# Graph attention and a clipped state scan on eight cores: fourteen zero matmuls and eight weight pieces at the opening, and outer products shared out anew among three engines

## The chip, the cores and the metric

The kernel runs on all 8 cores of one Trainium2 chip. Each core takes 2 of the 16 batch elements and works alone: no core waits for another. The metric is the device time in microseconds of the slowest core, as the median of several runs. Smaller is better.

The engines go by the profile's names: PE is TensorE (PEld its weight loads), DVE is VectorE, ACT is ScalarE, POOL is GpSimd, SP is SyncE, which here only issues transfers. Each engine runs its own instructions in the order in which the program gives them, and waits on semaphores for the others.

## What is computed

Two residual layers on `x` (16 x 128 x 128). The first is a graph attention of four steps with five edge types (0 is no edge), the second a selective state scan whose state is clipped at every step:

```python
q_base = elu(lin(q_encoding, w_qin, b_qin))
for t in range(4):
    cmd = lin(q_base, w_qt[t], b_qt[t])
    pl, pc = lin(x_loc, w_pl, b_pl), lin(xc, w_pc, b_pc)
    x_joint = concat([x_loc, xc, pl * pc])
    q, k, v = lin(x_joint, w_q), lin(x_joint, w_k) * lin(cmd, w_pk), lin(x_joint, w_v) * lin(cmd, w_pv)
    edge_score = sum over types i of where(adj == i, (q @ w1_i)[:, :, None] + (k @ w2_i)[:, None, :], 0)
    prob = softmax(where(adj > 0, leaky(edge_score), -9e15))
    x_ctx = lin(concat([xc, prob @ v]), w_mu, b_mu)
x = x + lin(concat([x_loc, x_ctx]), w_cb, b_cb)

xr, gate = split(x @ W_in.T);  xc = silu(causal_conv4(xr + cond) + b_conv)
xn = layernorm(xc) * ln_g + ln_b
Bm, Cm, dt = split(xn @ W_xproj.T)
Ad = 1 - tanh(A_log) * 0.01 * tanh(dt @ W_dt.T + b_dt)
Bd = Bm * minimum(norm(xn), 1)
h = clip(h * Ad + Bd * xn, -10, 10)      # 128 steps, 16 states x 256 channels
x = x + ((sum over states of Cm * h) + D * xn) * silu(gate) @ W_out.T
```

## The kernel before

The program has no tiling framework: each engine's order is written out by hand in one block per engine, and everything between engines goes through named semaphores. There are three stages.

**Opening.** SyncE loads the weights `W` in seven pieces (`W_CUTS`, `load_w`), with the row vectors `ROWS` ahead of the last; ScalarE issues the smaller loads (mask row, `XT`, `ADJ`, `BITS`, `SMALL`, `W16`). TensorE begins with eight matmuls on a zero tile (`stay_warm(WARM[0], 1)`), then runs small matmuls on the question vector, with a few zero matmuls between (`WARM`): question, mask product, `cmd`, `pk`/`pv`, folds of the query and key weights, and the product `PL`. VectorE's order has `masks(0)`, which reads `ADJ`, ahead of `cmd`.

**Attention loop.** Eight slots (four steps, two elements, in turn). For slot n TensorE runs `third_part`, `score_rows`, `value_part`, then `scores`, `context` of the slot before, `values`, and `mask_scores(n + 1)`. VectorE runs `joint`, `both_sides`, `edges`, `leaky`, `row_maximum`. For slot 0, `mask_scores(0)` stands ahead of the loop; `masks(1)` stands behind `joint(0)`.

**Middle and scans.** For each element b a chain of small steps makes the scan's inputs: `convolve`, silu (`XS`), statistics, `projections`, `normed` (`XN`), step size `th`, `inverse_decay` (`ia`), running products `inv`, its three bfloat16 parts (`first_part`, `left_over`, `second_part`, `all_parts` into `Y3`), the input weights `BT`, the scaled triangle `TRI`, and `first_states`. Element 0's silu is made from a tanh and a product; element 1's and both gates use the Silu function, for which ScalarE loads another table.

The clipped scan is then cut into 16 units of 4 channel groups (`UNITS`, 8 for each element). Unit u needs:

- an outer product `E` of `XN` and `BT` (`outer`, 128 x 512). VectorE makes units 1, 2, 8, 9, 10, GpSimd 0 and 3 to 7, ScalarE 11 to 15 (`e_engine`);
- `upper(u)` on TensorE: eight matmul instructions with `TRI` and one with `Y3` into one of four banks; ScalarE's `upper` copies the bank to `HI`; TensorE's `lower(u)` adds the other bound to the bank;
- `scan(u)` on VectorE: one scan over bank and `HI` into `V` (`NV` = 4 buffers);
- `weighted(u)` on GpSimd, `V` times `CR` into `HI` (the last one on VectorE), and `collect(u)` on TensorE, which sums over states.

TensorE's order is `upper(u)`, `lower(u - 1)`, the side steps of `side[u]`, `collect(u - 4)`. The side steps prepare element 1 and the linear part of the output (`skip_part`, `add_linear`, which needs `MT` from VectorE's `causal`). VectorE's order puts element 1's preparation and its own outer products between the scans. GpSimd's order has all its outer products ahead of `weighted(0)`. At the end come `gate`, `project_out` and `result`, and SyncE stores the output.

Matmuls are in fp32, which the profile shows as two PE and two PEld instructions for each `mm`.

## Time and profile before

| | us |
|---|---|
| median of the runs | 114.94 (114.67 to 115.65) |
| the profiled execution | 114.21 |
| its span on the slowest core (core 2) | 112.4 |
| spans of the other cores | 109.7 to 112.2 |

| engine | busy, us | share of span |
|---|---|---|
| PE | 98.0 | 87% |
| PEld | 72.5 | 65% |
| DVE | 71.9 | 64% |
| ACT | 36.3 | 32% |
| POOL | 36.4 | 32% |

The page is of core 2. Its busy times are those of one execution; a busy PE includes pipelined matmuls whose ends are modelled. In the chain of waits each piece of time is put down to the work that was waited for. In a timeline a row's idle time, in brackets, is that of its engine just before it, with what ended it; rows with xN merge N instructions that follow on each other.

### The profile page before, as it was taken

The page shows a single profiled execution, that of the slowest core. Times are in us where ns is not written, and L with a number is a line of the kernel's source. Part 1 is how long each engine was busy: PE and PEld are TensorE (multiplying, and loading weights), DVE is VectorE, ACT ScalarE, POOL GpSimd, SP SyncE. Part 2 cuts the span into 40 slices and gives each one's busy share as a digit, 9 for nine tenths or more (in the row PEclk, how much of TensorE's full clock was granted, in tenths as well). Part 3 has the DMA queues.
Part 4 walks back from the last instruction along what each step waited for, and adds up shares of the span by engine and source line. Part 5 has one row for each costly group of instructions (what it writes and reads, how often), then busy time and mean ns, then how long its engine had stood idle before and what let it go on. Part 6 is the DMA issues. An engine that isn't in the chain of part 4 may idle for free.

```text
span 112.4 us, 1975 instructions; the slowest of 8 cores (109.7 to 112.4 us)
## 1 busy us (share of the span) xinstructions
PE 98.0 (87%) x733; PEld 72.5 (65%) x733; DVE 71.9 (64%) x190; ACT 36.3 (32%) x104; POOL 36.4 (32%) x54
## 2 busy tenths in 40 slices
PE   6996999799999999999989979934959994999961
PEld 2543897678878879786867648823736672675631
DVE  5402431768769778765637788989097996176781
ACT  5030001233433332422674035600252984123200
POOL 2000101000192000000204924299942786247640
PEclk9999999999999999999999999998599999999998
DMA  3799950000000000000000000000000000000001
GB/s 42 147 258 290 296 208 13 0 6 3 0 0 0 6 3 0 0 0 6 0 0 0 0 0 0 6 3 0 0 0 0 0 9 0 0 0 0 0 6 47
DMA packets 1948, 3.79 MB, mean 34 GB/s; under 512 B 241, under 2 KB 1154, under 8 KB 1938
## 3 DMA queue, kind: packets, MB, share of 16 engines
q1 hardware_dynamic: 1440, 3.21, 10.6%
q10 hardware_dynamic: 498, 0.44, 1.2%
q8 instruction: 6, 0.10, 0.3%
q14 instruction: 4, 0.03, 0.1%
HBM read 3.52 MB, written 0.13 MB: 33 GB/s over the span
## 4 chain that ended last, share of the span: by engine, by line
PE 67%; DVE 11%; DMA 8%; issue 6%; POOL 3%; ACT 2%; ACTq 0%; DVEq 0%; POOLq 0%
PE banks L300 65%; DMA ADJ<-adj 8%; DVE V L989 2%; POOL E L274 2%; DVE ES L760 1%; DVE TRI L680 1%; POOL HI L279 1%; DVE UCUT L680 1%; PE banks L399 1%; DVE HI L279 1%; ACT L1071 1%; PE banks L493 1%; DVE NM L680 1%; DVE E L274 1%; ACT JUNK L1071 0%
## 5 line engine op out<-in xcount | busy, mean ns | idle before, releaser
L989 DVE TENSOR_TENSOR_SCAN V<-banks,HI 128x512 f32<-128x512 f32 x16 | 19.2, 1212 | 7.2 <-PE banks L300 7.2
L279 POOL TENSOR_TENSOR HI<-V,CR 128x512 f32<-128x512 f32 x15 | 19.7, 1323 | 11.2 <-DVE V L989 11.1
L300 PE MATMUL banks<-TRI,E 128*128 128x128 f32 x128 | 19.2, 295 | 0.2 <-DVE E L274 0.2
L300 PEld LDWEIGHTS banks<-TRI,E 128*128 128x128 f32 x128 | 16.5, 200 | 3.1 <-issue 2.7
L1071 ACT ACTIVATE HI<-banks 128x508 f32<-128x508 f32 x16 | 9.5, 594 | 26.4 <-PE banks L300 26.3
L300 PE MATMUL banks<-idle 128*128 128x512 bf16 x25 | 10.0, 547 | 1.0 <-DVE idle L685 1.0
L300 PE MATMUL banks<-HI,W 128*32 128x128 f32 x128 | 6.7, 286 | 4.4 <-POOL HI L279 4.3
L300 PE MATMUL banks<-Y,BITS 128*128 128x512 bf16 x32 | 10.2, 395 | 0.1
L760 DVE TENSOR_REDUCE ES<-banks 128x128 f32<-128x512 f32 x8 | 5.5, 691 | 6.0 <-PE banks L300 6.0
L300 PE MATMUL banks<-XC,W 128*128 128x128 f32 x44 | 9.3, 294 | 0.0
L1237 POOL TENSOR_TENSOR root<-root_of,consts 128x1 f32<-128x1 f32 x2 | 1.1, 563 | 23.2 <-DVE root_of L680 23.2
L300 PEld LDWEIGHTS banks<-HI,W 128*32 128x32 f32 x128 | 2.6, 108 | 8.3 <-POOL HI L279 4.7
L300 PEld LDWEIGHTS banks<-XC,W 128*128 128x128 f32 x44 | 6.9, 198 | 0.1
L274 POOL TENSOR_TENSOR E<-XN,BT 128x512 f32<-128x512 f32 (+1 forms) x7 | 6.5, 942 | 1.6 <-DVE BT L677 1.6
L1071 ACT ACTIVATE PT<-banks 128x128 f32<-128x128 f32 x8 | 2.2, 278 | 12.1 <-PE banks L399 12.1
L300 PEld LDWEIGHTS banks<-idle 128*128 128x128 bf16 x25 | 3.0, 135 | 4.6 <-issue 2.9
L1071 ACT ACTIVATE E<-XN,BT 128x160 f32<-128x160 f32 x16 | 5.5, 416 | 0.0
L300 PE MATMUL banks<-XT,W 128*128 128x128 f32 (+1 forms) x22 | 5.1, 314 | 0.0
L683 DVE SCALAR_TENSOR_TENSOR PP<-banks,W,PL 128x128 f32<-128x128 f32 x8 | 2.8, 350 | 3.0 <-PE banks L300 2.9
L1071 ACT ACTIVATE VT<-banks,pvb,pv 128x128 f32<-128x128 f32 x8 | 3.6, 453 | 3.1 <-PE banks L300 3.1
L1071 ACT ACTIVATE EX<-EL,nmax 128x128 f32<-128x128 f32 x8 | 3.2, 402 | 3.5 <-DVE nmax L769 3.5
L1216 POOL TENSOR_SCALAR nA<-nA 128x16 f32<-128x16 f32 x1 | 0.3, 287 | 12.4 <-ACT nA L1071 12.4
(180 smaller groups left out, 190.5 us busy)
## 6 DMA issues: line engine op xcount, KB each, us to landing
ROWS<-rows SPq DMA_DIRECT2D x1, 912.0 KB, 11.4
W<-w SPq DMA_DIRECT2D x2, 384.0 KB, 7.1
W<-w SPq DMA_DIRECT2D x1, 512.0 KB, 11.3
W<-w SPq DMA_DIRECT2D x1, 320.0 KB, 10.1
W<-w SPq DMA_DIRECT2D x1, 288.0 KB, 9.8
XT<-xT ACTq DMA_DIRECT2D x1, 128.0 KB, 6.2
ADJ<-adj ACTq DMA_DIRECT2D x1, 128.0 KB, 8.5
W<-w SPq DMA_DIRECT2D x1, 128.0 KB, 9.1
```

What stands on the lines that cost most here:

```text
L274: return e.tensor_tensor(E[:, u, first * P:(first + groups) * P].rearrange("p (g n c) -> p g n c", n=NST, c=CG), x4, b4, ALU.mult)
L279: return e.tensor_tensor(HI[:, u, :].rearrange("p (g t) -> p g t", g=GU), V[:, u % NV, :].rearrange("p (g t) -> p g t", g=GU), CR[:, u // ...
L300: return nc.tensor.matmul(o, a, b, start=start, stop=stop, **k)
L399: nc.tensor.transpose(bank[U_BANK[n % B]][:, TP], PR[:, n, :], ident).then_inc(s["p_turned"], 1)
L493: x = nc.tensor.transpose(bank[4 + b][:, c * S:(c + 1) * S], XS[:, b, c * P:(c + 1) * P], ident)
L680: return nc.vector.tensor_scalar(o, a, s1, s2, op0) if op1 is None else nc.vector.tensor_scalar(o, a, s1, s2, op0, op1)
L683: return nc.vector.scalar_tensor_tensor(out=o, in0=a, scalar=sc, in1=b, op0=op0, op1=op1)
L760: nc.vector.tensor_reduce(ES[:, n, :], banks[:, 0:TYPES, cols(n % B)].rearrange("p k j -> p j k"), AX.X, ALU.max).then_inc(s["es_ready"], 1)
L989: nc.vector.tensor_tensor_scan(V[:, u % NV, :], bank[u % NBANKS], HI[:, u, :], 0.0, ALU.max, ALU.min).then_inc(s["v_ready"], 1)
L1071: return nc.scalar.activation(o, i, f, bias=bias, scale=scale, **k)
L1216: ts(nA[:, 1, :], nA[:, 0, :], -0.01, None, ALU.mult).then_inc(s["na_ready"], 1)
L1237: tt(root[:, 0, b:b + 1], root_of[:, 0, b:b + 1], consts[:, 3:4], ALU.pow).then_inc(s["norm_root"], 1)
```

## The change

Two halves come together.

*Opening.* The weights are cut into eight pieces: the old second piece (`wqt`, `wpk`, `wpv`) becomes two. `WARM` goes from (8, 3, 2, 2, 2, 8) to (8, 6, 2, 3, 2, 2): fourteen zero matmuls stand ahead of `cmd`, and two in place of eight ahead of the first unit. The mask product moves behind the `cmd` matmuls. `BITS` and `ADJ` are issued behind the exponential of the question, `BITS` first. VectorE runs `masks(0)` behind `joint(0)`, `masks(1)` behind `row_maximum(0)`, `pick` behind the key fold and three memsets behind `row_maximum(1)`. TensorE runs `mask_scores(0)` behind slot 0's value parts.

*Middle and scans.* Both silus and both gates are made from tanh, with a product on VectorE (`silu_product`, `silu_gate`; the missing factors go into `XS_GAIN` and into the 0.5 of `gate`). `first_part`, `second_part` and `running_sums` go from VectorE to ScalarE; `rest` and the reciprocal of `growth` are kept in PSUM; `first_states` reads its operands from PSUM. `TRI` is no longer needed by `first_factors`: ScalarE's `first_inputs` scales instead. VectorE makes the outer products of units 0, 8, 9, 10, GpSimd 1 to 4 (behind `rest_ready` of element 0) and 11, ScalarE 5 to 7 and 12 to 15. `NV` is 6. The scan's banks are turned by two (`scan_bank`). `collect` runs in batches at sides 7, 8, 11 and 15 and at the end, `project_out(0)` at side 13.

The diff, cut to its core:

```diff
-XS_GAIN = (2, 1)
+XS_GAIN = (2, 2)
-NV = 4
-WARM = (8, 3, 2, 2, 2, 8)
-ACT_UNITS = 11
+NV = 6
+WARM = (8, 6, 2, 3, 2, 2)
+ACT_RUNS = ((5, 8), (12, 16))
-W_CUTS = [0] + [AT[name][0] for name in ("wqt", "wq", "wpl", "wv", "wmun", "winx")] + [WIDE]
+W_CUTS = [0] + [AT[name][0] for name in ("wqt", "wpk", "wq", "wpl", "wv", "wmun", "winx")] + [WIDE]
...
-            return "dve" if u in (1, 2, 8, 9, 10) else "pool"
+            return "dve" if u in (0, 8, 9, 10) else "pool"
...
+        def rest(b):
+            return bank[4 + b][0:IROWS, 256:256 + S]
+        def scan_bank(u):
+            return bank[(u + 2) % NBANKS]
...
             mm(bank[6][:, 0:B], w("wqin"), w("qenc")).then_inc(s["question_product"], 1)
-            pe.wait_ge(s["consts_ready"], 1)
-            pe.wait_ge(s["mask_loaded"], 16)
-            mm(bank[0][:, 0:TOK], consts[0:1, 0:1].broadcast_to((1, P)), MROW[:]).then_inc(s["mask_product"], 1)
             stay_warm(WARM[1], 1)
...
             x.then_inc(s["cmd_product"], 1)
+            pe.wait_ge(s["consts_ready"], 1)
+            pe.wait_ge(s["mask_loaded"], 16)
+            mm(bank[0][:, 0:TOK], consts[0:1, 0:1].broadcast_to((1, P)), MROW[:]).then_inc(s["mask_product"], 1)
             stay_warm(WARM[2], 1)
+            pe.wait_ge(s["w2_loaded"], 16)
...
                 third_part(n)
                 if n == 0:
+                    stay_warm(WARM[4], 1)
                     pe.wait_ge(s["arep_ready"], 2)
...
-            stay_warm(WARM[4], 1)
-            mask_scores(0)
             for n in range(SLOTS - 1):
                 rows_and_values(n)
+                if n == 0:
+                    mask_scores(0)
...
-            condition(1)
             turn(last)
             kept_context(last)
+            condition(1)
+            context(last)
             turn_convolved(0)
-            context(last)
             gate(0)
             project(0)
             convolve(1)
-            turn_convolved(1)
+            turn_decay(0)
+            first_inputs(0)
             gate(1)
-            first_inputs(0)
-            turn_decay(0)
             first_inputs_everywhere(0)
-            project(1)
             turn_products(0)
-            stay_warm(WARM[5], 3)
+            stay_warm(WARM[5], 2)
             first_factors(0)
...
-            side = {0: lambda: rows_of_bc(0), 1: lambda: (weights_everywhere(0), linear_part(0)),
-                    4: lambda: (skip_part(0), add_linear(0), first_inputs(1), turn_decay(1)),
-                    5: lambda: (first_inputs_everywhere(1), turn_products(1)), 6: lambda: first_factors(1),
-                    7: lambda: rows_of_bc(1), 8: lambda: (weights_everywhere(1), linear_part(1)), 10: lambda: (skip_part(1), add_linear(1))}
+            side = {0: lambda: turn_convolved(1), 1: lambda: (project(1), rows_of_bc(0)), 2: lambda: (weights_everywhere(0), linear_part(0), first_inputs(1)),
+                    3: lambda: (turn_decay(1), first_inputs_everywhere(1)), 4: lambda: turn_products(1), 5: lambda: (skip_part(0), add_linear(0)),
+                    6: lambda: first_factors(1), 7: lambda: (rows_of_bc(1), collects(0, 3)),
+                    8: lambda: (weights_everywhere(1), linear_part(1), collect(3)), 9: lambda: (skip_part(1), add_linear(1)),
+                    11: lambda: collects(4, 8), 13: lambda: [project_out(0, c) for c in range(OC)], 15: lambda: collects(8, 12)}
...
-                if u >= 4:
-                    collect(u - 4)
             lower(UNITS - 1)
-            for c in range(OC):
-                project_out(0, c)
-            for u in range(UNITS - 4, UNITS):
-                collect(u)
-            for c in range(OC):
-                project_out(B - 1, c)
+            collects(12, UNITS - 1)
+            project_out(B - 1, 0)
+            collect(UNITS - 1)
+            project_out(B - 1, 1)
...
-            v.wait_ge(s["adj_loaded"], 16)
-            masks(0)
             v.wait_ge(s["cmd_product"], 1)
...
                 joint(n)
                 if n == 0:
-                    masks(1)
+                    v.wait_ge(s["adj_loaded"], 16)
+                    masks(0)
...
                 row_maximum(n)
+                if n == 0:
+                    masks(1)
...
             normed(0)
+            silu_gate(0)
             step_times_a(0)
             decay(0)
             inverse_decay(0)
             own_group(0)
             products(0)
-            first_part(0)
+            silu_product(1)
+            input_weights(0)
+            outer_dve(0)
+            growth(0)
             left_over(0)
-            input_weights(0)
-            running_sums(0)
-            second_part(0)
-            growth(0)
+            first_states(0)
             all_parts(0)
             output_weights(0)
-            first_states(0)
-            next_outer()
             spread(1)
-            next_outer()
             moments(1)
             variance(1)
+            silu_gate(1)
+            centre(1)
             scan(0)
-            centre(1)
             projections(1)
-            scan(1)
-            causal(0)
             normed(1)
             step_times_a(1)
             decay(1)
             inverse_decay(1)
-            scan(2)
+            scan(1)
             own_group(1)
             products(1)
+            scan(2)
+            input_weights(1)
+            growth(1)
+            output_weights(1)
+            left_over(1)
+            causal(0)
             scan(3)
...
+            all_parts(1)
+            outer_dve(8)
             scan(4)
...
+            outer_dve(9)
+            scan(5)
             first_states(1)
-            next_outer()
-            scan(5)
             scan(6)
-            next_outer()
+            outer_dve(10)
             scan(7)
-            next_outer()
             scan(8)
+            causal(1)
             gate(0, 0)
...
-                if u == UPB + 1:
-                    causal(1)
                 if u == UPB + 4:
                     gate(0, 1)
...
             weighted(nc.vector, UNITS - 1).then_inc(s["q_last_ready"], 1)
+            result(0)
             gate(B - 1, 0)
             gate(B - 1, 1)
-            result(0)
...
+            pool.wait_ge(s["rest_ready"], 1)
+            outer_pool(1)
+            outer_pool(2)
+            norm_root(1)
+            outer_pool(3)
+            outer_pool(4)
             for c in range(OC):
                 reorder(0, c)
             skip(0)
...
+            weigh(0)
             cap_root(1)
+            weigh(1)
+            weigh(2)
+            weigh(3)
+            outer_pool(11)
+            weigh(4)
...
```

ScalarE's new order in the scans is `first_decays(0)`, `running_sums(0)`, `first_part(0)`, `first_inputs(0)`, `gate_tanh(1)`, `second_part(0)`, and then the copies `upper(u)` with pieces of its outer products (`outer_states`, one instruction for each of 16 states) between them: units 5 to 7 are complete after `upper(4)`, units 12 to 15 after `upper(10)`.

## Rows read from the trace of the kernel before

**Rows 1.** The page, part 4: share of the chain of waits by engine.

```profile
PE 67%; DVE 11%; DMA 8%; issue 6%; POOL 3%; ACT 2%; ACTq 0%; DVEq 0%; POOLq 0%
```

**Rows 2.** Busy time by stretch, core 2: start:end length, each engine busy (xinstructions), PEclk.

```profile
7.46:20.87 13.41, 12.21 (x54) 9.82 (x54) 4.40 (x26) 0.50 (x2) 0.59 (x2) 1.00 0.59 188
...
53.50:67.64 14.14, 12.78 (x80) 9.29 (x80) 9.76 (x30) 6.14 (x17) 5.33 (x10) 1.00 0.00 0
67.64:81.68 14.04, 10.63 (x77) 8.73 (x78) 10.53 (x20) 3.90 (x11) 10.41 (x13) 0.88 0.01 2
81.68:91.65 9.97, 8.54 (x78) 5.99 (x82) 8.90 (x13) 6.55 (x19) 5.60 (x5) 1.00 0.00 0
91.65:106.72 15.07, 13.41 (x129) 9.09 (x128) 9.03 (x11) 5.22 (x11) 8.51 (x7) 1.00 0.01 2
```

**Rows 3.** Timeline, core 2, opening: start, duration, engine, line, operation [idle before <-releaser].

```profile
7.46 1.78 PEld L300 LDWEIGHTS banks<-qbase,W 128*128 128x128 f32 x8 [1.03 <-DMA W<-w]
...
10.49 0.63 DVE L680 TENSOR_SCALAR NM<-ADJ 128x128 bf16<-128x128 int32 x4 [4.71 <-DMA ADJ<-adj]
...
11.25 1.02 PE L300 MATMUL banks<-cmd,W 128*128 128x8 f32 x4 [1.05 <-DVE cmd L677]
...
20.87 0.50 PE L300 MATMUL banks<-R,L 2*128 2x128 f32 x8 [0.15 <-DVE L L680]
...
22.28 0.38 PE L300 MATMUL banks<-NM,BITS 128*128 128x128 bf16 x4 [0.44 <-DVE ES L760]
...
22.49 0.29 DVE L769 TENSOR_REDUCE nmax<-EL 128x1 f32<-128x128 f32 x1
```

**Rows 4.** Timeline, core 3, TensorE in the opening.

```profile
7.37 0.59 PE L300 MATMUL banks<-idle 128*128 128x512 bf16 x2
10.07 1.02 PE L300 MATMUL banks<-cmd,W 128*128 128x8 f32 x4 [2.11 <-DVE cmd L677]
10.95 1.01 PE L300 MATMUL banks<-idle 128*128 128x512 bf16 x2
```

**Rows 5.** Timeline, core 2, middle.

```profile
55.49 1.28 ACT L1071 ACT_TABLE_LOAD   x1
...
58.52 0.18 DVE L677 TENSOR_TENSOR tha<-th,nA 128x16 f32<-128x16 f32 x1 [1.60 <-ACT th L1071]
...
64.46 0.38 PE L300 MATMUL banks<-Y,BITS 128*128 128x512 bf16 x1
...
66.04 1.13 PE L300 MATMUL banks<-TRI,E 128*128 128x128 f32 x8 [0.20 <-DVE E L274]
...
67.64 1.22 DVE L989 TENSOR_TENSOR_SCAN V<-banks,HI 128x512 f32<-128x512 f32 x1 [0.54 <-PE banks L300]
```

**Rows 6.** Timeline, core 2, VectorE on SBUF data.

```profile
63.86 1.20 DVE L680 TENSOR_SCALAR UCUT<-UNEG,banks 128x32 f32<-128x32 f32 x1
...
75.53 0.72 DVE L926 CAST p<-inv 48x128 bf16<-48x128 f32 x1
...
76.29 1.25 DVE L683 SCALAR_TENSOR_TENSOR rest<-p,W,inv 48x128 f32<-48x128 bf16 x1
...
77.57 1.18 DVE L934 CAST p<-rest 48x128 bf16<-48x128 f32 x1
...
85.46 0.31 DVE L680 TENSOR_SCALAR UCUT<-UNEG,banks 128x32 f32<-128x32 f32 x1
```

**Rows 7.** Timeline, core 2, scans.

```profile
77.45 0.50 PE L300 MATMUL banks<-HI,W 128*32 128x128 f32 x8 [3.41 <-POOL HI L279]
...
77.88 2.08 PE L300 MATMUL banks<-TRI,E 128*128 128x128 f32 x8
...
98.07 1.22 DVE L989 TENSOR_TENSOR_SCAN V<-banks,HI 128x512 f32<-128x512 f32 x1 [3.14 <-PE banks L300]
...
105.58 2.34 DVE L989 TENSOR_TENSOR_SCAN V<-banks,HI 128x512 f32<-128x512 f32 x2 [0.65 <-PE banks L300]
```

**Rows 8.** Timeline, core 2, tail.

```profile
109.31 0.29 DVE L677 TENSOR_TENSOR Z<-banks,GATE 128x128 f32<-128x128 f32 x1 [0.34 <-PE banks L300]
```

More of the change, by code:

```diff
@@ L522, in upper @@
             def upper(u):
-                k = u % NBANKS
                 if u >= NBANKS:
@@ L564, in collect, with collects @@
                     x.then_inc(s["y_product"], 1)
+            def collects(a, b):
+                for u in range(a, b):
+                    collect(u)
             def skip_part(b):
@@ new lines, in _ @@
+            keep_turned(SLOTS - 1)
+            turned(0)
+            gate_tanh(0)
+            step_size(0)
+            squares(0)
+            conv_tanh(1)
+            first_decays(0)
+            running_sums(0)
+            first_part(0)
+            first_inputs(0)
+            gate_tanh(1)
+            second_part(0)
+            outer_states(0, 0, 2)
+            upper(0)
+            turned(1)
+            outer_states(0, 2, 2)
+            upper(1)
+            keep_rows(0)
+            outer_states(0, 4, 2)
@@ new lines, in _ @@
+            step_size(1)
+            upper(2)
+            keep_weights(0)
+            squares(1)
+            first_decays(1)
+            outer_states(0, 6, 3)
+            upper(3)
+            outer_states(0, 9, 3)
+            first_part(1)
+            upper(4)
+            outer_states(0, 12, 4)
+            second_part(1)
+            running_sums(1)
+            first_inputs(1)
+            upper(5)
+            outer_states(1, 0, 2)
+            upper(6)
+            outer_states(1, 2, 2)
@@ L1201, in _ @@
+            upper(7)
+            keep_rows(1)
+            outer_states(1, 4, 2)
+            upper(8)
+            keep_weights(1)
+            outer_states(1, 6, 3)
+            upper(9)
+            outer_states(1, 9, 3)
+            upper(10)
+            outer_states(1, 12, 4)
+            for u in range(11, UNITS):
+                upper(u)
         @block.gpsimd
@@ L1248, in _, with outer_pool, weigh @@
             cap_root(0)
-            pool.wait_ge(s["bt_ready"], 1)
-            pool.wait_ge(s["xn_ready"], 1)
-            for first in (0, GU // 2):
-                outer(nc.gpsimd, 0, first, GU // 2).then_inc(s["e_pool_ready"], 1)
+            def outer_pool(u):
+                pool.wait_ge(s["bt_ready"], u // UPB + 1)
+                pool.wait_ge(s["xn_ready"], u // UPB + 1)
+                outer(nc.gpsimd, u).then_inc(s["e_pool_ready"], 1)
+            def weigh(u):
+                pool.wait_ge(s["cr_ready"], u // UPB + 1)
+                pool.wait_ge(s["v_ready"], u + 1)
+                weighted(nc.gpsimd, u).then_inc(s["q_ready"], 1)
+            pool.wait_ge(s["rest_ready"], 1)
[4 more added lines that the diff above has]
+            outer_pool(4)
             for c in range(OC):
@@ L1255, in _ @@
             skip(0)
-            side = {3: lambda: reorder(1, 0), 4: lambda: reorder(1, 1), 5: lambda: skip(1)}
-            ahead = E_ORDER["pool"][1:]
-            for u in ahead[:1]:
-                outer(nc.gpsimd, u).then_inc(s["e_pool_ready"], 1)
-            norm_root(1)
-            for u in ahead[1:2]:
-                outer(nc.gpsimd, u).then_inc(s["e_pool_ready"], 1)
-            cap_root(1)
-            for u in ahead[2:]:
-                outer(nc.gpsimd, u).then_inc(s["e_pool_ready"], 1)
-            for u in range(UNITS - 1):
-                if u in side:
-                    side[u]()
-                pool.wait_ge(s["cr_ready"], u // UPB + 1)
-                pool.wait_ge(s["v_ready"], u + 1)
-                weighted(nc.gpsimd, u).then_inc(s["q_ready"], 1)
+            weigh(0)
+            cap_root(1)
+            weigh(1)
[3 more added lines that the diff above has]
+            weigh(4)
+            reorder(1, 0)
+            weigh(5)
+            reorder(1, 1)
+            weigh(6)
+            skip(1)
+            for u in range(7, UNITS - 1):
+                weigh(u)
 def bits_of(a):
```

188 lines of the change are left out of this document (85 added, 103 removed).

## The prediction

> **What bounds the kernel now.** I read the chain of waits first, then the busy time by stage, then the timeline of each stage, always on core 2, the slowest. The chain is 67% TensorE and 8% one transfer, ADJ [rows 1]. TensorE is named because every engine runs a fixed order and TensorE's holds most of the work, not because it is full everywhere. The stages show it [rows 2]: between the first scan (67.64) and the fifth (81.68) TensorE is busy 10.63 of 14.04 us and its clock drops to 0.88, while VectorE is busy 10.53 and GpSimd 10.41: three engines, each waiting for the other two. Four scans of some 1.2 us should not take 14. From the ninth scan on (91.65) TensorE is the bound, 13.41 of 15.07. The opening, up to the first scores matmul at 20.87, is a chain of small matmuls and loads. The attention loop behind it is hardly touched.
>
> Three readings carry the rest. In the opening VectorE waits 4.71 us for ADJ, because the masks stand in its order ahead of `cmd`, and TensorE waits 1.05 us for `cmd` [rows 3]. In the middle an operation of VectorE on SBUF data can be held until a GpSimd product ends: UCUT takes 1.20 us beside one and 0.31 without, and `rest` 1.25 [rows 6]. In the scans TensorE waits 3.41 us for the first weighted product, because GpSimd makes three outer products before it, and the next eight TRI matmuls take 2.08 us where the same group took 1.13 [rows 5, 7].
>
> **The change, part by part.** All sums are for core 2.
>
> *Opening.* The masks leave the place ahead of `cmd`; ADJ is only needed behind the first joint product, about 8 us later, so its wait is covered (if ADJ, now issued about 5 us later, landed as much later, near 15.5, it would still be ahead of its use near 17). BITS goes ahead of ADJ in ScalarE's queue and SMALL and W16 behind; those two are first used in the loop, and ScalarE itself has nothing to do until the mask product, so the issue time of the four is covered too. The second weight piece shrinks from 768 columns to 512; TensorE waited 1.03 us for it [rows 3], and I estimate half a microsecond back. Against that stand four more zero matmuls in all ahead of the folds, and the mask product, moved behind the `cmd` matmuls. What decides is the clock. At the low clock throughout, the six zeros end as late as the matmuls on that piece began, the mask product fills the time that ADJ's wait took, and the scores stay near 20.87: a gain of 0. At the high clock throughout, TensorE's 12.21 us of work from 7.46 to 20.87 [rows 2] would halve, a gain of up to 6.1; the loads hold that back, and I bound it at 4.4. On core 3 TensorE did run fast at 7.37 (two zeros in 0.59 us), waited 2.11 us for `cmd`, and came back slow (two zeros in 1.01) [rows 4]; the column of the granted clock reads 1.00 all the same [rows 2], so here I go by durations, which lie at 2.4 and at 1.2 GHz. The change shortens that wait but still leaves small matmuls and two waits for weights, so I take the end near the low clock: 2.0 gained.
>
> The Trainium skill (TensorE: Matmul & The Clock Gate, "What's actually happening") says that the default clock is the throttled one and that activity releases it. By that rule fourteen zeros in a row lift every core early; core 3's rows agree that it rises there and also falls again; by the rule alone the gain would be the whole 4.4.
>
> Given back at once: masks(1) now stands behind the row maximum of step 0, and the second mask matmuls wait for it. Before, they start 1.41 us after the first scores (20.87 to 22.28); the maximum ends at 22.78, four masks take another 0.63, so now 2.6: 1.2 us lost [rows 3]. The memsets moved into step 1 stand ahead of a joint product that TensorE waits for: I put 0.25 on the three. Opening: -2.0 + 1.45 = -0.55, with ends +1.45 and -2.95.
>
> *Middle, up to the first scan.* With tanh in place of silu the second table load goes. The load, 1.28 us, and what follows it hold the step size back, and VectorE waits 1.60 us for it [rows 5]. The new silu_gate(0), a 256-column pass that I put at 0.45, comes ahead of the same instruction, so 1.0 to 1.15 is gained.
>
> The Trainium skill (ScalarE: Activation LUTs, "What ACT_TABLE_LOAD costs") puts a switch at 2.66 us with its drain; the row shows 1.28 and no such drain, and the row decides. By the page the sum would be 1.4 lower.
>
> Next, first_part, second_part and TRI leave VectorE for ScalarE, which waits there anyway, against silu_product(1) and unit 0's outer product (0.7) entering it. TensorE no longer runs eight zeros and project(1) ahead of the first unit. Y3's product, at 64.46 before, comes at about 63.1: -1.36 [rows 5]. Then lower(0) no longer waits for VectorE's outer product of unit 1, which started late, behind the 1.20 us of UCUT, and let the matmuls of unit 1 begin only at 66.04. GpSimd now makes unit 1's, from about 61.9 to 63. So the first scan moves from 67.64 to about 65.1: -2.5 in all (ends -1.0, the table load alone, and -3.5).
>
> *First to fifth scan.* VectorE's own order bounds it afterwards. Its 10.53 us of busy time [rows 2] lose two casts, to ScalarE, that took 0.72 and 1.18 beside GpSimd's products [rows 6], and the centring, about half a microsecond, to the time ahead of the first scan; they gain Y3's sum and an outer product, together about one: 9.2. To this come waits: normed(1) has two SBUF inputs and can meet the last early outer product of GpSimd (0.6), input_weights(1) waits for TensorE's transpose (0.35), and unit 5's outer product, now ScalarE's, is ready near 73.5, so TensorE idles some 1.6 us and the fifth scan's bank is full near 75.3. I take 10.5 against 14.04: -3.5. left_over(1) keeps its 1.25 [rows 6]: its inputs stay in SBUF and GpSimd weights at that time. Ends: -1.5 (two more operations held by 0.9 each) and -4.5.
>
> *Fifth to ninth scan.* VectorE sheds TRI and moves one outer product ahead, but TensorE must wait for first_states(1) before rows_of_bc(1), then runs three collects at once; behind them stand units 8 and 9, which VectorE waits for. I get 9.3 against 9.97: -0.65 (ends 0 and -2).
>
> *Ninth to last scan.* Units went by at (105.58 - 98.07)/4 = 1.88 us with a collect each [rows 7]; without it, from the 1.13 of eight TRI matmuls [rows 5] and two passes of Y, which overlap in part, I estimate 1.3, and the collects come in batches of four, 1.4. But two side steps now wait on VectorE with everything of TensorE queued behind: skip_part(1) for MT, which follows the ninth scan, and project_out(0) for the gate that follows the thirteenth. They make 4.1 and 3.55 us between two scans. Added up: 4.1 + 1.3 + 2.7 + 1.35 + 3.55 + 1.3 + 1.65 = 15.95 against 15.07: +0.85 (ends -1 and +2.5).
>
> *Tail.* collect(15) stands behind project_out(1, 0), so behind result(0) and a gate, each about 0.29 [rows 8], and a matmul pair: +0.7 (ends 0 and +1).
>
> **Sum.** -0.55 - 2.5 - 3.5 - 0.65 + 0.85 + 0.7 = -5.65. The profiled execution took 114.21 us, so 108.6; it lies 0.73 below the median of the runs (114.94), and the same saving from there gives 109.3. I predict 109.0.
>
> **The rivals.** (B) *The opening stays fast.* With the gaps around 8 to 10 us filled, no core falls back until the loads are used up. For it: the rise on core 3. Against: its fall, and that the slowest of eight cores counts. The opening then nets -2.95: 106.6.
>
> (C) *Apart in time fails.* What is left with two SBUF inputs (centre(1), normed(1), left_over(1), three outer products of VectorE) meets GpSimd's products all the same, and each is held by up to 0.9 us, as UCUT was [rows 6]. For it: GpSimd's outer products 3 and 4 run exactly when centre(1) and normed(1) come. Against: the early ones start only behind left_over(0), and most operations now read PSUM. Four more holds of 0.9 cost 3.6: 112.6.
>
> (D) *TensorE slows in the scans.* The wait for unit 5 and the two side steps leave idle stretches of some 1.7 us each. After 3.41 us of idleness the clock was down and one unit's TRI matmuls cost 0.95 more, the stage's mean clock being 0.88 [rows 2, 5, 7]; with the other matmuls of such a stretch I put one fall at 1.9. Against: in the last stretch TensorE was idle for 1.66 us of 15.07, most of it in the one wait that makes a scan 3.14 us late, and its clock stayed at 1.00 [rows 2, 7]. Three falls cost 5.7, which is the whole gain: 114.7 and above from the third fall on, slower than before if a fourth comes; one or two leave it at 111 to 113.
>
> **How the numbers follow.** The forecast 0.50 (its own range 107 to 111.2), B 0.25, C 0.15, D 0.10. About 1%, 1.15 us, is what a measurement here can tell from no change, so "faster" means below 113.8. The forecast, B and most of C lie there, and a third of D: 0.88. Within 1%: the worst of C and half of D, 0.07. Slower, above 116.1: 0.05. The range, 105.5 to 112.8, takes in B with an early middle and C, and leaves out D's third fall and the best of everything.
>
> **What would show it.** On the profile after: no ADJ wait ahead of `cmd`; first scores at 18.5 to 19.5 on the slowest core (16.5 if B); second mask matmuls 2.6 us behind them; one table load in all; the first scan 14.2 us or so behind the first convolution product, which is 2.5 less than now; fifth scan 10.5 after the first; UCUT at 0.31 both times; TensorE waiting before skip_part(1) and before project_out(0). The prediction is wrong if VectorE's queue is not what bounds the first scans, if ScalarE's sixteen outer-product pieces for units 5 to 7 come much later than 73.5, or if the slowest core is set by a late load.

## The result, and the profile after

The changed kernel takes 110.43 us (median of 4 runs, 109.96 to 112.29) against 114.81 for the kernel before (4 runs beside it): ratio 0.9605, 95% interval 0.9511 to 0.9699. Each ratio in this document leaves out executions in which some cores ran longer at a lower clock; the run `loads_first` below had none without, so its ratio is the least certain. The prediction was 109.0, between 105.5 and 112.8. The profiled execution took 109.96, with a span of 108.2 on core 6, the slowest (before: 114.21, span 112.4, core 2).

The page of the changed kernel: the granted clock of TensorE in 40 slices (part 2) and the chain of waits by engine (part 4).

```profile
PEclk9999997555579999999999999999999999999996
...
PE 64%; DMA 12%; DVE 12%; issue 6%; ACT 2%; POOL 2%; ACTq 0%; DVEq 0%; POOLq 0%
```

One slice is 2.7 us. The clock starts high and falls in the seventh slice (16.2 to 18.9 us); it is back only near 31. A transfer, ADJ again, has a larger share of the chain than before (12% against 8%, [rows 1]). Busy time by stretch on core 6, in the columns of [rows 2]: the opening, the middle from the condition's product (TE by SMALL) to the first scan, then first to fifth, fifth to ninth, and ninth to last scan.

```profile
5.69:19.14 13.45, 8.20 (x58) 6.44 (x58) 3.84 (x19) 1.83 (x5) 0.59 (x2) 0.93 0.72 208
53.91:67.74 13.83, 13.28 (x79) 10.39 (x79) 9.27 (x36) 7.01 (x24) 4.54 (x7) 1.00 0.00 1
67.74:77.49 9.75, 8.30 (x65) 6.93 (x64) 8.78 (x19) 8.47 (x28) 7.97 (x11) 1.00 0.01 3
77.49:86.56 9.07, 8.93 (x86) 6.33 (x84) 7.03 (x10) 5.14 (x15) 9.07 (x9) 1.00 0.00 1
86.56:101.70 15.14, 12.36 (x141) 10.08 (x145) 9.13 (x10) 5.86 (x14) 7.81 (x7) 1.00 0.01 1
```

For the kernel before, the condition's product on core 2 is the one row of its timeline that is missing above:

```profile
50.89 0.69 PE L300 MATMUL banks<-TE,SMALL 5*128 5x256 f32 x2
```

With it the two spans can be cut at the same places (core 2 before, core 6 after; us):

| stretch | before | after | change | predicted |
|---|---|---|---|---|
| start to first scores | 20.87 | 19.14 | -1.73 | -2.0 |
| first scores to TE by SMALL | 30.02 | 34.77 | +4.75 | +1.45 |
| TE by SMALL to first scan | 16.75 | 13.83 | -2.92 | -2.5 |
| first to fifth scan | 14.04 | 9.75 | -4.29 | -3.5 |
| fifth to ninth scan | 9.97 | 9.07 | -0.90 | -0.65 |
| ninth scan to the last one's end | 16.27 | 16.37 | +0.10 | +0.85 |
| tail | 4.48 | 5.27 | +0.79 | +0.7 |
| sum | 112.4 | 108.2 | -4.20 | -5.65 |

Middle, scans and tail gain 7.2 us, 2.1 more than predicted; the second line of the table loses 4.75, 3.3 more than predicted. The rows of that stretch, timeline of core 6:

```profile
4.71 0.34 ACTq L1075 DMA_DIRECT2D BITS<-bits  x1
5.08 1.06 ACTq L1076 DMA_DIRECT2D ADJ<-adj  x1
...
15.24 0.23 DVE L737 TENSOR_REDUCE pick<-BITS 98x1 f32<-98x4 bf16 x2 [4.37 <-DMA BITS<-bits]
...
16.30 0.46 PE L306 MATMUL banks<-PP,AREP 128*98 128x128 f32 x2 [4.15 <-DVE PP L690]
...
17.04 0.39 PE L306 MATMUL banks<-PP,W 128*128 128x128 f32 x2
...
17.81 0.63 DVE L687 TENSOR_SCALAR NM<-ADJ 128x128 bf16<-128x128 int32 x4 [1.57 <-DMA ADJ<-adj]
...
18.50 0.61 PE L306 MATMUL banks<-NM,BITS 128*128 128x128 bf16 x4 [1.07 <-DVE NM L687]
...
19.14 0.81 PE L306 MATMUL banks<-R,L 2*128 2x128 f32 x8
...
21.95 0.61 PE L306 MATMUL banks<-NM,BITS 128*128 128x128 bf16 x4 [1.28 <-DVE NM L687]
...
26.23 0.81 PE L306 MATMUL banks<-R,L 2*128 2x128 f32 x8
...
31.70 0.50 PE L306 MATMUL banks<-R,L 2*128 2x128 f32 x8
```

BITS is there 10.5 us after its issue, ADJ 12.7. VectorE waits 4.37 us for BITS and TensorE 4.15 behind it. The matmul pairs that follow still run at the high clock (0.39 a pair); then TensorE waits another 1.07 for the masks from ADJ, and from there it runs at 1.2 GHz (the mask product takes 0.61 where it took 0.38 in [rows 3], the scores 0.81 where they took 0.50). From first to second scores it is 7.09 us, to the third another 5.47; before, each step was 3.91 or 3.90. The whole stretch from first scores to TE by SMALL takes 32.8 to 34.9 us on the eight cores, and 30.0 to 30.1 before. Core 1 hardly waited for BITS (0.57 us) and had its high clock back at the first scores, yet its second step is 6.41 us. Its TensorE rows:

```profile
17.95 0.50 PE L306 MATMUL banks<-R,L 2*128 2x128 f32 x8
20.45 0.40 PE L306 MATMUL banks<-NM,BITS 128*128 128x128 bf16 x4 [1.54 <-DVE NM L687]
...
21.02 0.63 PE L306 MATMUL banks<-XT,AREP 128*98 128x128 f32 x2
...
24.36 0.50 PE L306 MATMUL banks<-R,L 2*128 2x128 f32 x8
```

Here the wait for `masks(1)` (1.54 us) is followed by some 3 us of matmul pairs at 0.63 in place of 0.38. So there were two suspects: the late loads and the late masks, each with the clock that falls behind its wait.

### The profile page after: what moved, and what is told of

It reads as the page before. It is cut to its first block, busy times and chain, and to the rows that moved or that the text cites. A ratio compares the mean times of both kernels' runs of the same rounds, so it can differ in the third digit from the quotient of the medians.

```text
span 108.2 us, 1997 instructions; the slowest of 8 cores (105.0 to 108.2 us)
## 1 busy us (share of the span) xinstructions
PE 91.1 (84%) x731; PEld 71.4 (66%) x731; DVE 66.8 (62%) x187; ACT 40.2 (37%) x124; POOL 36.0 (33%) x52
## 4 chain that ended last, share of the span: by engine, by line
PE 64%; DMA 12%; DVE 12%; issue 6%; ACT 2%; POOL 2%; ACTq 0%; DVEq 0%; POOLq 0%
PE banks L306 62%; DMA ADJ<-adj 12%; DVE V L989 2%; DVE ES L761 1%; POOL HI L285 1%; DVE NM L687 1%; ACT E L1066 1%; PE banks L405 1%; DVE Z L690 1%; ACT HI L1066 1%; POOL root L1279 1%; DVE OUT L684 1%; DVE EL L690 0%; DVE ia L904 0%; DVE XN L690 0%
## 5 line engine op out<-in xcount | busy, mean ns | idle before, releaser
L306 PE MATMUL banks<-TRI,E 128*128 128x128 f32 x128 | 17.7, 281 | 1.5 <-ACT E L1066 1.5
L306 PEld LDWEIGHTS banks<-TRI,E 128*128 128x128 f32 x128 | 15.8, 191 | 2.6 <-issue 2.1
L1066 ACT ACTIVATE HI<-banks 128x508 f32<-128x508 f32 x16 | 9.5, 594 | 13.8 <-PE banks L306 13.7
L1066 ACT ACTIVATE E<-XN,BT 128x96 f32<-128x96 f32 (+1 forms) x32 | 10.1, 377 | 0.0
L306 PE MATMUL banks<-idle 128*128 128x512 bf16 x23 | 7.3, 449 | 1.0 <-DVE idle L692 1.0
L306 PEld LDWEIGHTS banks<-XC,W 128*128 128x128 f32 x44 | 8.0, 224 | 0.1
L1066 ACT ACTIVATE PT<-banks 128x128 f32<-128x128 f32 x8 | 2.2, 277 | 15.6 <-PE banks L405 15.6
L306 PE MATMUL banks<-PP,AREP 128*98 128x128 f32 x16 | 4.0, 339 | 4.4 <-DVE PP L690 4.3
L280 POOL TENSOR_TENSOR E<-XN,BT 128x512 f32<-128x512 f32 x5 | 5.7, 1164 | 2.8 <-DVE banks L690 2.8
L306 PEld LDWEIGHTS banks<-PP,AREP 128*98 128x98 f32 x16 | 2.5, 193 | 5.7 <-DVE PP L690 5.7
L306 PE MATMUL banks<-NM,BITS 128*128 128x128 bf16 x32 | 3.8, 254 | 2.4 <-DVE NM L687 2.4
L306 PE MATMUL banks<-HI,W 128*32 128x128 f32 x128 | 4.9, 278 | 0.8 <-POOL HI L285 0.8
L1066 ACT ACTIVATE U<-banks 128x128 f32<-128x128 f32 x8 | 2.2, 278 | 7.4 <-PE banks L306 7.4
```

What stands on the lines that cost most here:

```text
L280: return e.tensor_tensor(E[:, u, first * P:(first + groups) * P].rearrange("p (g n c) -> p g n c", n=NST, c=CG), x4, b4, ALU.mult)
L306: return nc.tensor.matmul(o, a, b, start=start, stop=stop, **k)
L1066: return nc.scalar.activation(o, i, f, bias=bias, scale=scale, **k)
```

## The experiments

**The two halves.** `open_only` is the kernel before with the hunks of the opening (weight pieces, load order, masks, `pick`, memsets, mask product, and the zeros); `middle_only` is the changed kernel with the same hunks reversed. The zeros of the two:

```diff
-WARM = (8, 3, 2, 2, 2, 8)
+WARM = (8, 6, 2, 3, 2, 8)
```

```diff
-WARM = (8, 6, 2, 3, 2, 2)
+WARM = (8, 3, 2, 2, 2, 2)
```

> The kernel before with the new opening alone (zeros, weight pieces, load order, masks, mask product); middle and scans as before. The prediction's own sum (opening -0.55) expects 114.3, next to 114.8 before. What the trace of the changed kernel suggests (the block behind the loop, TE by SMALL, starts at 53.91 there against 50.89 before) expects +2 to +3, so 116.8 to 117.8.

> The changed kernel with the opening put back: middle and scans alone. The prediction's sum for these (-5.1) expects 109.7 next to 114.8. The trace of the changed kernel, whose first scan to end gain is 7.3 us when counted from TE by SMALL, expects 107.5. Under 108.5 means that the opening half loses time, over 110.4 that it gains.

Measured: `open_only` 117.91 us, ratio 1.0205 (1.0137 to 1.0273); `middle_only` 108.53, ratio 0.9412 (0.9348 to 0.9477), all of it below the interval of the whole change. On the opening half alone the kernel is 2% slower; the other half alone gives 6%, and 1.0205 times 0.9412 is 0.9605, the ratio of the whole change. The prediction's sign for the opening was wrong.

**The two suspects, one at a time and together.**

`loads_first` moves two issues in ScalarE's queue:

```diff
             act.dma_start(XT[:].rearrange("p b t -> p (b t)"), xT).then_inc(s["x_loaded"], 16)
+            act.dma_start(BITS[:].bitcast(U16), bits).then_inc(s["bits_loaded"], 16)
+            act.dma_start(ADJ[:], adj.rearrange("p (b t) -> p b t", b=B)).then_inc(s["adj_loaded"], 16)
             act.wait_ge(s["question_parts"], 1)
             a_(qexp[:], qneg[:], ACT.Exp).then_inc(s["question_exp"], 1)
-            act.dma_start(BITS[:].bitcast(U16), bits).then_inc(s["bits_loaded"], 16)
-            act.dma_start(ADJ[:], adj.rearrange("p (b t) -> p b t", b=B)).then_inc(s["adj_loaded"], 16)
```

`masks_early` moves `masks(1)` in VectorE's slot 0; `combined` has both and the three memsets of slot 1 back ahead of the loop.

```diff
                 both_sides(n)
+                if n == 0:
+                    masks(1)
                 edges(n)
...
                 row_maximum(n)
-                if n == 0:
-                    masks(1)
```

> The changed kernel with one edit: ScalarE issues BITS and ADJ ahead of its wait for the question, at about 2 us in place of 4.7 to 5.5. Theory 1 (what the opening loses is the late loads: VectorE waits for BITS until 14.0 to 16.0 and for ADJ until 16.4 to 17.8): both land about 3 us earlier, the first scores come at 15 to 16 on the slowest core in place of 19.5, TensorE's idle stretch ahead of them shrinks from about 4 us to under 1.5, and the time falls from 110.4 to about 107.4. Theory 2 (the loss is the masks of the second sample, now behind the row maximum): the second scores still come 6.4 us or more behind the first, so the time follows the first scores alone, 108 to 109. Rival: the two loads only trade places with the weight pieces; folds wait for weights instead and the time stays at 110.4.

> The changed kernel with one edit: the masks of the second sample stand ahead of edges(0), where VectorE waits for TensorE, in place of behind the row maximum. Theory 2 expects the distance of second from first scores to fall from 6.4 to 7.1 to about 3.9 to 4.2, on a core whose clock is high, since both the wait (1.3 to 1.5) and the low clock behind it (matmuls at 0.63 in place of 0.38) go: 107.9. Theory 1 (clock already lost in the load wait) keeps the slow matmuls and takes only the wait: 109.2. If TensorE's order hides it: 110.4.

> The changed kernel with three edits in the opening: BITS and ADJ issued ahead of ScalarE's wait for the question, the masks of the second sample ahead of edges(0), the three memsets back ahead of the loop. Theory (late loads and late masks together, with the TensorE clock that falls in each of the two idle stretches, are all that the opening loses): first scores at 15 to 18, second 3.9 to 4.2 behind them, third 3.9 behind those, TE by SMALL 30.0 behind the first scores as before the change, so at 45 to 48.2; total 102.5 to 104.5. If the two losses share one clock fall and do not add: 106 to 107. If something else in the opening bounds it (weight pieces): first scores stay at 18, total 106.

Measured: `loads_first` 109.34 (ratio 0.9515, 0.9454 to 0.9576), `masks_early` 109.37 (0.9498, 0.9434 to 0.9561), `combined` 105.32 (0.9107, 0.9046 to 0.9169). Alone, neither can be told from the changed kernel by its interval, and neither reached the full gain that its own theory gave it; the four runs of `loads_first` spread from 106.75 to 110.20. Together, with the three memsets, they give 5 us. The traces say why. In `loads_first` VectorE waits for BITS or ADJ on no core any more (GpSimd's cast of BITS, the first row below, shows when BITS was there) and the first scores come at 14.87 to 18.22 (17.82 to 19.48 in the changed kernel). But the second still come 5.0 to 6.5 us behind them, since TensorE's wait for the masks (1.5 to 1.6 us) is still there. Timeline of core 4 of `loads_first`:

```profile
8.16 0.29 POOL L1253 CAST IDENT<-BITS 128x128 f32<-128x128 bf16 x1 [6.82 <-DMA BITS<-bits]
...
16.26 0.50 PE L306 MATMUL banks<-R,L 2*128 2x128 f32 x8
...
18.86 0.50 PE L306 MATMUL banks<-NM,BITS 128*128 128x128 bf16 x4 [1.63 <-DVE NM L687]
...
22.76 0.50 PE L306 MATMUL banks<-R,L 2*128 2x128 f32 x8
```

In `masks_early` the core that stayed at the high clock (7) takes 3.90 us from first to second scores, the others 5.1 to 6.0: their clock was already lost in the waits for BITS and ADJ (scores at 0.81). In `combined` every core takes 3.90 to 3.96. Core 4 of `combined`:

```profile
14.69 0.51 PE L306 MATMUL banks<-R,L 2*128 2x128 f32 x8
16.10 0.38 PE L306 MATMUL banks<-NM,BITS 128*128 128x128 bf16 x4 [0.45 <-DVE ES L765]
18.60 0.50 PE L306 MATMUL banks<-R,L 2*128 2x128 f32 x8
```

TE by SMALL starts at 44.4 to 47.9 there, about as expected, and at 50.7 to 53.9 in the changed kernel. The total is 0.8 above the expected band; on cores 7 and 0 the first scan comes 15.1 us behind TE by SMALL in place of 13.8, which is the subject of `zeros4` below.

**What the zeros and the eighth piece do.** Both runs start from `combined`; `few_zeros` has the old counts, `seven_pieces` the old cuts, with the waits on the pieces renumbered.

```diff
-WARM = (8, 6, 2, 3, 2, 2)
+WARM = (8, 3, 2, 2, 2, 2)
```

```diff
-W_CUTS = [0] + [AT[name][0] for name in ("wqt", "wpk", "wq", "wpl", "wv", "wmun", "winx")] + [WIDE]
+W_CUTS = [0] + [AT[name][0] for name in ("wqt", "wq", "wpl", "wv", "wmun", "winx")] + [WIDE]
```

> The kernel with the three edits of the opening (105.3), with the zero matmuls of the opening put back to the old counts: 3 in place of 6 behind the question, 2 in place of 3 ahead of the folds. Theory (the zeros keep TensorE at its high clock until the weights are there): matmuls on the weights of the folds and the first score rows run at the low clock on more cores (0.63 for a pair in place of 0.38), first scores 1 to 2.5 us later, 106.5 to 107.5. Rival (the loads set the pace, the zeros only fill waits): 105.0 to 105.6. If the zeros themselves are in the way: 104.5.

> The kernel with the three edits of the opening (105.3), with the weights in seven pieces as before (the second piece 768 columns in place of 512 and 256). The prediction put half a microsecond on the eighth piece: 105.8. Rival (the folds' weights, the piece behind, are what TensorE waits for in any case, 0.4 to 0.8 us in the traces): 105.3, no change. If fewer pieces land faster: 104.8.

Measured: `few_zeros` 106.48 (ratio 0.9242, 0.9196 to 0.9288), 1.2 us slower than `combined`, intervals apart. The key folds (`gk`) run at 1.2 GHz (1.47 for six) on all eight cores, in `combined` at 2.4 GHz (0.83) on six of eight, and the first scores come at 17.4 to 19.7 in place of 14.4 to 17.9. On three cores (3, 4, 7) the folds' weights also came late, at 11.2 to 11.4; on the other five the matmuls on them start at 9.9 to 10.1, as in `combined` (9.5 to 10.1). One core of each, `few_zeros` core 2 and `combined` core 4:

```profile
9.86 1.44 PE L306 MATMUL banks<-W 128*128 128x4 f32 x6 [1.00 <-DMA W<-w]
11.16 1.47 PE L306 MATMUL banks<-gk,W 128*128 128x32 f32 x6
```

```profile
10.57 0.83 PE L306 MATMUL banks<-gk,W 128*128 128x32 f32 x6
```

The zeros do what they are for, though not on every core: in `combined` the clock falls ahead of the first scores on cores 0, 1, 6 and 7, whose first scores come at 15.8 to 17.9, and not on the other four (14.4 to 14.7). `seven_pieces` took 106.27 (0.9187, 0.9134 to 0.9241): 0.95 more than `combined`, but the intervals meet. On three cores TensorE waits 0.82 to 1.17 us for the larger second piece; these and a fourth have their first scores at 17.7 to 19.5; the other four, without such a wait, have them at 13.4 to 14.4, earlier than any core of `combined`. That the piece helps the slowest core is likely, not settled.

**The middle.** Two runs put back one cause each, from the changed kernel: `table_back` a load of ScalarE's other table, `not_apart` the overlap of VectorE's and GpSimd's first outer products.

```diff
             turned(0)
+            a_(warm[:, 1:2], eps[:], ACT.Silu).then_inc(s["table_warm"], 1)
             gate_tanh(0)
```

```diff
-            pool.wait_ge(s["rest_ready"], 1)
             outer_pool(1)
```

> The changed kernel with one ScalarE instruction more: a Silu of four elements between turned(0) and gate_tanh(0), which brings the second table load back to its old place; everything else stays tanh. The prediction's term (the load holds the step size back, 1.0 to 1.15) expects tha and the first scan 1.0 to 1.15 later relative to TE by SMALL, and 111.5. Counted in the trace of the changed kernel (ScalarE's gate tanh would start at 60.1 instead of 58.8 and th at 60.4 instead of 59.9): 0.6 later, 111.0. Rival: ScalarE's slack hides it, 110.4.

> The changed kernel without GpSimd's wait for the left-over parts: its outer product of unit 1 starts as soon as its inputs are there (63.4 in place of 64.6 on core 6), beside VectorE's outer product of unit 0. Theory (a VectorE operation with two inputs in SBUF is held until a GpSimd product ends): VectorE's outer product of unit 0 takes 1.2 to 1.7 in place of 0.76 for the pair, or left_over, in part, is held; first unit's matmuls start 0.5 to 0.9 later (64.44 to 65.1), and so does the first scan: 111.0 to 111.3. Rival (the two engines do not collide there, and GpSimd gains 1.2 us of lead): first scan unchanged, later ones of units 1 to 4 earlier, 109.9 to 110.4.

Measured: `table_back` 111.29 (ratio 0.9682, 0.9647 to 0.9717). Core 6:

```profile
52.76 0.69 PE L306 MATMUL banks<-TE,SMALL 5*128 5x256 f32 x2
...
57.64 1.28 ACT L1066 ACT_TABLE_LOAD   x1
...
59.78 0.17 DVE L684 TENSOR_TENSOR tha<-th,nA 128x16 f32<-128x16 f32 x1
...
68.35 1.22 DVE L989 TENSOR_TENSOR_SCAN V<-banks,HI 128x512 f32<-128x512 f32 x1 [1.86 <-PE banks L306]
```

In the changed kernel, core 6:

```profile
60.46 0.17 DVE L684 TENSOR_TENSOR tha<-th,nA 128x16 f32<-128x16 f32 x1
```

`tha` comes 7.02 us behind TE by SMALL in `table_back`, against 6.55 in the changed kernel and 7.63 in the kernel before (58.52 in [rows 5]). So `tha` gained 1.08, what the prediction put on this term (1.0 to 1.15), but the load of 1.28 us is only 0.47 of it. The other 0.6 belongs to what else moved around it; in the kernel before ScalarE also ran element 1's activation, which waited for TensorE, ahead of `th`. No run takes that part by itself. The first scan is 15.6 behind on seven cores and 16.93 on one, and the first unit runs at the low clock on all eight (its eight matmuls take 1.68 to 2.08). On core 6 the first scan is 1.75 later than in the changed kernel: 0.47 from the load and some 1.3, about what the fall of the clock costs elsewhere.

The Trainium skill (ScalarE: Activation LUTs, "What ACT_TABLE_LOAD costs") gives 2.66 us with a drain for such a switch. The row shows 1.28 and the step that waits moves by 0.47; the measurement decides.

`not_apart` took 113.18 (0.9814, 0.9743 to 0.9886): 2.75 us more for one wait less. VectorE on core 6 of `not_apart`, then the same rows of the changed kernel:

```profile
62.22 1.63 DVE L280 TENSOR_TENSOR E<-XN,BT 128x256 f32<-128x256 f32 x2
63.78 0.25 DVE L951 RECIPROCAL banks<-banks 128x16 f32<-128x16 f32 x1
63.94 0.99 DVE L690 SCALAR_TENSOR_TENSOR banks<-p,W,inv 48x128 f32<-48x128 bf16 x1
```

```profile
63.40 0.76 DVE L280 TENSOR_TENSOR E<-XN,BT 128x256 f32<-128x256 f32 x2
64.07 0.26 DVE L951 RECIPROCAL banks<-banks 128x16 f32<-128x16 f32 x1
64.24 0.26 DVE L690 SCALAR_TENSOR_TENSOR banks<-p,W,inv 48x128 f32<-48x128 bf16 x1
```

Both operations with two inputs in SBUF are held (0.76 to 1.63, 0.26 to 0.99); the reciprocal between them, in PSUM, is not. That is 1.6 us ahead of the first scan, which comes 15.29 behind TE by SMALL on five cores (+1.46) and 16.93 on the other three, where the clock falls as well. The expectation, 0.5 to 0.9, had counted one hold.

The Trainium skill (SBUF — State Buffer, "SBUF: two separate sides") says that of a VectorE operation with two SBUF inputs and a GpSimd operation that reads SBUF the first to start holds a shared pair of ports for its whole instruction, and the other fully blocks. These rows agree: 0.87 and 0.73 us more.

**The side steps' waits.** `side_waits` moves one step on TensorE and one on VectorE:

```diff
-                    11: lambda: collects(4, 8), 13: lambda: [project_out(0, c) for c in range(OC)], 15: lambda: collects(8, 12)}
+                    11: lambda: collects(4, 8), 14: lambda: [project_out(0, c) for c in range(OC)], 15: lambda: collects(8, 12)}
...
+            causal(1)
             scan(8)
-            causal(1)
             gate(0, 0)
```

> The changed kernel with the two side steps' waits eased: causal(1) ahead of the ninth scan instead of behind it, project_out(0) at unit 14 instead of 13. The prediction held that these two waits set two scan distances at 4.1 and 3.55 us; TensorE's waits there are 1.54 and 1.28 in the trace of the changed kernel. Theory: the distances of scans 9 to 10 and 13 to 14 shrink by about the waits, ninth to last scan 15.1 to 12.6, total 108.0. Rival: VectorE or GpSimd bounds the stretch and only the waits move: 110.0 to 110.4. Half of each: 109.2.

Measured: 106.46 (ratio 0.9276, 0.9244 to 0.9308), 4.0 us less. TensorE's rows in the changed kernel, core 6:

```profile
75.39 1.13 PE L306 MATMUL banks<-TRI,E 128*128 128x128 f32 x8 [1.45 <-ACT E L1066]
...
88.07 0.68 PE L306 MATMUL banks<-IDENT,XD 128*128 128x128 f32 x4 [1.54 <-issue]
...
97.20 0.49 PE L306 MATMUL banks<-Z,W 128*128 128x128 f32 x2 [1.28 <-DVE Z L690]
```

The second is put down to TensorE's own issue, but it ends with VectorE's `causal(1)` (MT, 87.70 to 87.97). The second and third are gone in `side_waits`. VectorE's scans 9 to 16, core 6 of the changed kernel and core 4 of `side_waits`:

```profile
86.56 1.22 DVE L989 TENSOR_TENSOR_SCAN V<-banks,HI 128x512 f32<-128x512 f32 x1 [1.29 <-PE banks L306]
90.56 2.55 DVE L989 TENSOR_TENSOR_SCAN V<-banks,HI 128x512 f32<-128x512 f32 x2 [2.40 <-PE banks L306]
94.41 2.55 DVE L989 TENSOR_TENSOR_SCAN V<-banks,HI 128x512 f32<-128x512 f32 x2 [1.30 <-PE banks L306]
99.05 3.88 DVE L989 TENSOR_TENSOR_SCAN V<-banks,HI 128x512 f32<-128x512 f32 x3 [1.91 <-PE banks L306]
```

```profile
86.06 1.22 DVE L989 TENSOR_TENSOR_SCAN V<-banks,HI 128x512 f32<-128x512 f32 x1 [1.11 <-PE banks L306]
88.27 2.55 DVE L989 TENSOR_TENSOR_SCAN V<-banks,HI 128x512 f32<-128x512 f32 x2 [0.81 <-PE banks L306]
92.12 2.55 DVE L989 TENSOR_TENSOR_SCAN V<-banks,HI 128x512 f32<-128x512 f32 x2 [1.30 <-PE banks L306]
94.77 1.22 DVE L989 TENSOR_TENSOR_SCAN V<-banks,HI 128x512 f32<-128x512 f32 x1
96.76 2.56 DVE L989 TENSOR_TENSOR_SCAN V<-banks,HI 128x512 f32<-128x512 f32 x2 [0.77 <-PE banks L306]
```

From the ninth scan to the end of the last it is 13.26 us (86.06 to 99.32) against 16.37: 3.1 less, a little more than the 2.8 of the two waits. Another 0.5 is an earlier start (TE by SMALL at 53.4 on the slowest core), which this edit does not cause. Together that is the 3.6 between the two profiled executions (109.96 and 106.39).

**The clock ahead of the first unit.** In the changed kernel the first scan comes 13.83 behind TE by SMALL on four cores and 15.1 on the other four.

```diff
-WARM = (8, 6, 2, 3, 2, 2)
+WARM = (8, 6, 2, 3, 2, 4)
```

> The changed kernel with one number changed: four zero matmuls in place of two ahead of first_factors(0). In the trace of the changed kernel the eight TRI matmuls of the first unit take 1.16 on four cores and 2.07 on the other four, and the first scan comes 13.83 or 15.1 behind TE by SMALL. Theory (TensorE's clock falls in the idle stretch ahead of the first unit on those four cores, and two more zeros of 0.21 us each fill part of it): all cores at 13.8 to 14.1, time down by up to 1.0 on the slowest core, 109.4 to 110.4. Rival: the fall has been decided earlier, among the small matmuls, so still two values, each up to 0.2 later: 110.4 to 110.6.

Measured: 109.70 (ratio 0.9504, 0.9464 to 0.9544), which the interval does not set apart from the changed kernel; but in the trace the first scan comes 13.97 behind TE by SMALL on all eight cores. TensorE on core 0 of the changed kernel, then of `zeros4`:

```profile
62.97 2.07 PE L306 MATMUL banks<-TRI,E 128*128 128x128 f32 x8
```

```profile
61.66 1.04 PE L306 MATMUL banks<-idle 128*128 128x512 bf16 x4
63.15 1.16 PE L306 MATMUL banks<-TRI,E 128*128 128x128 f32 x8
```

Two zeros more cost 0.14 us and take away a fall that costs 1.3 where it happens. The change had gone from eight to two there; with eight, in the kernel before, the same matmuls take 1.16 on all eight cores.

**All together.** `all_edits` is `combined` with the edits of `side_waits` and of `zeros4`.

> All edits so far on the changed kernel: loads ahead of the question, masks of the second sample ahead of edges(0), memsets ahead of the loop, causal(1) ahead of the ninth scan, project_out(0) at unit 14, four zeros ahead of first_factors(0). If the opening's 5.1 and the scans' 3.1 (16.37 to 13.27 from the ninth scan to the end of the last) add: 105.3 - 3.1 = 102.2, with the zeros' part 101.2 to 102.2. If they share something: 103.5 to 105.

Measured: 101.84 us (100.72 to 102.17), ratio 0.8829 (0.8779 to 0.8880). The sum that the expectation gave, 101.2 to 102.2, came out: the gains add. It is faster than both kernels, by 13 us against the kernel before and by 8.6 against the changed one.

## Why the prediction was right and where it was wrong

The total lies in the range and 1.4 us above the forecast. Two errors of opposite sign stand behind that: the loss in the opening was 3.3 us larger than forecast, and the middle and the scans gained 2.1 more. That they cancel in large part is luck. For the opening as a whole the prediction had -0.55; on the slowest core it lost 3.0, and `open_only` shows the loss by itself.

**The opening's give-back was mis-sized: +1.45 predicted, +4.75 measured.** The first scores came where they were forecast (18.5 to 19.5 on the slowest core; 19.14), and the second mask matmuls 2.81 us behind them (2.6). The failed step is "the second mask matmuls wait for it ... 1.2 us lost": it priced the wait and not the clock that goes with it. Behind it TensorE runs at 1.2 GHz, and on core 1, whose clock was high at the first scores, the step cost 2.5. On core 6, where the clock was already low, the first two steps cost 3.2 and 1.6. A second step failed too: "its wait is covered". ADJ was put near 15.5 and its use near 17; ADJ came at 16.4 to 17.8, and BITS, whose landing the prediction did not estimate at all, at 14.0 to 16.0, when VectorE had been waiting for 0.6 to 4.8 us. What the early clock had gained (score rows done by 12.1 on core 6) was lost in that wait, and the clock by the end of the wait for ADJ. A slowest core set by a late load is one of the signs that the prediction named for being wrong, and core 6 shows it. The memsets in slot 1 cost 0.26 (third scores 4.16 behind the second on core 1, before 3.90), as put (0.25).

**Rival B** (opening stays fast) describes core 6 of the changed kernel until 12 us, and in `combined` the opening of the four cores with first scores at 14.4 to 14.7. `few_zeros` shows that the zeros are a cause of it. The Trainium skill's rule on the clock (TensorE: Matmul & The Clock Gate, "What's actually happening"), by which activity releases the throttle, agrees with `few_zeros` (the key folds at 1.47 against 0.83) and with `zeros4` (the first unit at 1.16 against 2.07). The whole gain of 4.4 that the prediction set beside that rule did not come: the first scores on the slowest core came 1.73 earlier, held up by BITS and ADJ.

**The middle: -2.5 predicted, -2.92 measured.** The step size came 1.08 earlier (1.0 to 1.15 predicted), but not by the table load alone, which is worth 0.47. The order of engines is worth more: `not_apart` alone moves the first scan by 1.46. On four cores the clock falls ahead of the first unit (1.3 us), which the prediction did not foresee; it had booked the six zeros fewer as a gain only. Core 6 is not among them, so the spans compared above do not show it.

**The scans**: first to fifth 9.75 (predicted 10.5), with unit 5's wait at 1.45 (1.6) and `left_over(1)` held at 0.95 (1.25); fifth to ninth 9.07 (9.3). No run takes the parts of these two stretches from each other, so which of them gave the 5.2 us is read from the traces and not shown by an experiment. The two side-step distances were 4.0 and some 3.3 us (4.1 and 3.55), and `side_waits` shows that they did set the stretch. UCUT took 0.25 both times (0.31). The stretch lost 0.1 and not 0.85 because several steps came a little shorter than estimated: the two side steps by 0.1 and 0.2, the step from the eleventh to the twelfth scan 2.5 and not 2.7, the last two 1.3 each and not 1.3 and 1.65. The tail lost 0.79 (0.7).

**Rival C** (apart in time fails) did not happen as priced: of the operations that it names, centring and `normed(1)` took 0.48 each, and beside `left_over(1)` only unit 10's outer product was longer, 1.06 against 0.66; `not_apart` shows its price, 2.75 us for one lost wait against the 3.6 that was put on four holds. **Rival D** (clock falls in the scans) did not happen: on core 6 the clock reads 1.00 in every stretch from 53.91 on, with waits of 1.28 to 1.54 us in them.

## What to carry to other kernels

A wait of TensorE costs its length and, if the clock goes, about as much again behind it (1.2 forecast and 2.5 measured on core 1): price both, and look on every core, since the slowest counts. Before a load is moved behind other work in a queue, estimate where each load behind it lands too; 3 us later at issue were 6 us later at landing here. Two causes that hide each other show little one at a time, so take them away together before either is dismissed.

## What the runs showed that was not expected

- A later issue cost more than its delay: on core 4 BITS was there at 8.16 when issued at 1.97 (`loads_first`), and at 14.48 when issued at 5.17 (the changed kernel). Both times the weights were landing beside it; that they are the reason is not shown.
- The same program on eight cores falls in two groups ahead of the first unit, 13.83 or 15.1 us, by the clock alone; the distances between the scans behind differ by at most 0.2 us from core to core. Two zero matmuls made all eight alike.
- A wait of 1.54 us behind the small matmuls of a slot brought the low clock, while waits of 1.28 to 1.54 us between the dense units of the scans did not. The runs show both, not what decides.
